# Narrow attention in a decoder kernel: scores of four heads in row tiles of 32, and a new order of work on each engine

## The edit

The four copies of the keys become two-at-a-time copies for a whole batch entry, made on GpSimd alone. A mask gmask with four columns keeps, in each of the four blocks of 32 rows, one head of 8 rows. So copy q holds heads q, 4 + q, 8 + q and 12 + q, each in its own block of 32 rows, and the four heads of a group are scored by four matmuls with 32 rows each (row tiles), each into its own bank of `ring`: first 4 x (128 queries x 128 keys), then 4 x (128 queries x 256 keys), then 4 mask matmuls over 256 columns. All four banks hold one group, so the scores of the next group wait, bank by bank, for this group's exponentials.

The order of a step changes on each engine. TensorE: scores and masks; QK, V or OT; the product; the transposes back (now into `misc`); transposes of tiles 0 and 1; OUT, X2 or GATE; transposes of tile 2. ScalarE: the evictions of QK, V or OT; the eight exponentials; the copy of the third tile of transposes (it was on VectorE); the copy of `obank`. VectorE: four minima over pairs of banks; the division by the sums; the copies of two tiles. Scores are issued one wide step later (C_AT = 66) and transposed one step after their scores (CT = 1), so that transposes, products and expert matmuls keep their wide steps.

```diff
-        CT = 2
-        tiles = [(range(0, 4), 0), (range(0, 2), 1), (range(2, 4), 1)]
-        stat_of = [0, 4, 6]
-        KR, PR = 3, 4
+        CT = 1
+        PR = 3
+        RG = P // G
+        SW = P + S
+        TU = 3
-        kzn = take([P, KR, G, S])
+        kzn = take([P, 2, G, S])
-        pr = take([P, PR, TU, 512])
+        pr = take([P, PR, G, SW])
-        C_AT = NP + 1
+        C_AT = NP + 2
-            c_extras[s0 - (3 if b < B - 1 else 2)].insert(0, ("QK", b))
-            c_extras[s0 - 1].insert(0, ("V", b))
+            c_extras[s0 - 2 - late].append(("QK", b))
+            c_extras[s0 - 2].append(("V", b))
...
 # ScalarE, narrow_step (the order after)
+                    for e in c_first[s]:
+                        kind, b = e
+                        act.wait_ge(misc_done, misc_at[e] + 1)
...
+                    if 0 <= s < NGR:
+                        if s >= PR:
+                            act.wait_ge(c_pt_done, TU * (s - PR + 1))
+                        for r in range(G):
+                            if r % 2 == 0:
+                                act.wait_ge(c_max, 2 * s + r // 2 + 1)
+                            nc.scalar.activation(pr[:, s % PR, r, 0:P], ring[:, r, 0:P], ACT.Exp, bias=nmax[:, s, r:r + 1], scale=-1.0)
+                            nc.scalar.activation(pr[:, s % PR, r, P:SW], ring[:, r, P:SW], ACT.Exp, bias=nmax[:, s, G + r:G + r + 1],
+                                                 scale=-1.0).then_inc(c_ring_free, 1)
+                    if CT <= s < NGR + CT:
+                        g = s - CT
+                        n = TU * g + 2
+                        act.wait_ge(c_pt_done, n + 1)
...
+                        nc.scalar.copy(prT[g % 2][:, 2:4, :, P:S].rearrange("p h k q -> p (h k) q"),
+                                       ptb[:, n % 2, :].rearrange("p (h q) -> p h q", q=P)).then_inc(c_pt_act, 1)
+                    if CT < s <= NGR + CT:
...
+                        nc.scalar.copy(oT4[g % 2][:, :], obank[:, 0:S]).then_inc(c_o_free, 1)
 # TensorE, narrow_step
-                            nc.tensor.matmul(ring[:, n % RING, :], qTc[:, b % 2, c * P:(c + 1) * P], kzn[:, s % KR, heads[0]:heads[0] + nh, 0:nk],
-                                             start=True, stop=True)
-                            nc.tensor.matmul(ring[:, n % RING, :].rearrange("p (h k) -> p h k", h=nh)[:, :, c * P:nk], identb[:, :],
-                                             causal[:, :].unsqueeze(1).broadcast_to([P, nh, P]), start=False, stop=True,
-                                             skip_group_check=True).then_inc(c_ring_done, 1)
+                    if 0 <= s < NGR:
+                        b, q = s // NG, s % NG
+                        pe.wait_ge(kz_pool, 2 * b + q // 2 + 1)
+                        if s == 0:
+                            pe.wait_ge(ring_free, len(ring_at))
+                        for c, cols_c in enumerate((slice(0, P), slice(P, SW))):
+                            for r in range(G):
+                                if s >= 1 and c == 0:
+                                    pe.wait_ge(c_ring_free, G * (s - 1) + r + 1)
+                                lanes = slice(RG * r, RG * (r + 1))
+                                nc.tensor.matmul(ring[:, r, cols_c], qTc[lanes, b % 2, c * P:(c + 1) * P], kzn[lanes, b % 2, q, 0:(c + 1) * P],
+                                                 start=c == 0, stop=c == 1, skip_group_check=True)
+                        for r in range(G):
+                            nc.tensor.matmul(ring[:, r, :].rearrange("p (x k) -> p x k", k=P)[:, 0:3:2, :], identb[:, :],
+                                             causal[:, :].unsqueeze(1).broadcast_to([P, 2, P]), start=False, stop=True,
+                                             skip_group_check=True).then_inc(c_ring_done, 1)
+                    for e in c_first[s]:
+                        narrow_extra(e, s)
...
+                    if 0 <= s - CT - 2 < NGR:
+                        g = s - CT - 2
+                        pe.wait_ge(c_o_free, g + 1)
+                        pe.wait_ge(misc_free, misc_at["tr", g])
+                        for c in range(CB):
+                            ins = nc.tensor.transpose(misc[:, c * P:(c + 1) * P], oT4[g % 2][:, c * P:(c + 1) * P], ident[:, :])
+                        ins.then_inc(misc_done, 1)
+                    if CT <= s < NGR + CT:
+                        narrow_tiles(s - CT, 0)
+                        narrow_tiles(s - CT, 1)
+                    for e in c_then[s]:
+                        narrow_extra(e, s)
+                    if CT <= s < NGR + CT:
+                        narrow_tiles(s - CT, 2)
 # VectorE, narrow_step
+                    if 0 <= s < NGR:
+                        for r in (0, 2):
+                            dve.wait_ge(c_ring_done, G * s + r + 2)
+                            nc.vector.tensor_reduce(nmax[:, s, r:r + 2], ring[:, r:r + 2, 0:P], AX.X, ALU.min)
+                            nc.vector.tensor_reduce(nmax[:, s, G + r:G + r + 2], ring[:, r:r + 2, P:SW], AX.X, ALU.min).then_inc(c_max, 1)
...
 # GpSimd, narrow_step
+                    if -1 <= s < NGR - 1 and (s + 1) % NG == 0:
+                        b = (s + 1) // NG
+                        pool.wait_ge(misc_free, misc_at["QK", b] + 1)
+                        if b >= 2:
+                            pool.wait_ge(c_ring_done, G * NG * (b - 1))
+                        for j in (0, 2):
+                            nc.gpsimd.tensor_tensor(kzn[:, b % 2, j:j + 2, :], kTc[:, b % 2, :].unsqueeze(1).broadcast_to([P, 2, S]),
+                                                    gmask[:, j:j + 2].unsqueeze(2).broadcast_to([P, 2, S]), ALU.mult).then_inc(kz_pool, 1)
```

More of the change, by code:

```diff
@@ L494, in narrow_step @@
                 def narrow_step(s):
[L495 to L521, removed]
+                    for e in c_first[s]:
                         kind, b = e
-                        if kind in ("QK", "V", "OT"):
-                            act.wait_ge(misc_done, misc_at[e] + 1)
+                        act.wait_ge(misc_done, misc_at[e] + 1)
                         if kind == "QK":
                             if b >= 2:
-                                act.wait_ge(kz_pool, NG * (b - 1))
+                                act.wait_ge(kz_pool, 2 * (b - 1))
                             nc.scalar.activation(kTc[:, b % 2, :], misc[:, S:2 * S], ACT.Identity, bias=col("C_bk"))
@@ new lines, in narrow_tiles @@
+                def narrow_tiles(g, u):
+                    n = TU * g + u
+                    if u == 0:
+                        pe.wait_ge(c_ring_free, G * (g + 1))
+                    if g == 0 and u < 2:
+                        pe.wait_ge(pt_free, CB * NP)
+                    elif u == 1:
+                        pe.wait_ge(c_pt_act, g)
+                    else:
+                        pe.wait_ge(c_pt_free, 2 * g + u // 2)
+                    for k in range(4):
+                        r, lo = (k, 0) if u == 0 else (2 * (u - 1) + k // 2, P + k % 2 * P)
+                        ins = nc.tensor.transpose(ptb[:, n % 2, k * P:(k + 1) * P], pr[:, g % PR, r, lo:lo + P], ident[:, :])
+                    ins.then_inc(c_pt_done, 1)
@@ new lines, in narrow_extra @@
+                def narrow_extra(e, s):
+                    kind, b = e
+                    if misc_at[e]:
+                        pe.wait_ge(misc_free, misc_at[e])
+                    xb = xn_all[:, b * S:(b + 1) * S]
+                    if s == FIRST:
+                        pe.wait_ge(loadN, 96)
+                    if kind == "QK":
+                        nc.tensor.matmul(misc[:, 0:S], C_wq[:, :], xb, start=True, stop=True)
+                        ins = nc.tensor.matmul(misc[:, S:2 * S], C_wk[:, :], xb, start=True, stop=True)
+                    for c in range(CB):
+                        xc = xn_all[:, b * S + c * P:b * S + (c + 1) * P]
+                        out = misc[:, c * P:(c + 1) * P]
+                        if kind == "V":
+                            ins = nc.tensor.matmul(out, xc, C_wv[:, :], start=True, stop=True)
+                        elif kind == "OT":
+                            if c == 0:
+                                pe.wait_ge(misc_free, misc_at["tr", NG * (b + 1) - 1] + 1)
+                            ins = nc.tensor.transpose(out, oN[:, b % 2, c, :], ident[:, :])
+                        elif kind == "OUT":
+                            if c == 0:
+                                pe.wait_ge(misc_free, misc_at["OT", b] + 1)
+                            ins = nc.tensor.matmul(out, oTn[:, b % 2, c * P:(c + 1) * P], C_wp[:, :], start=True, stop=True)
+                        elif kind == "X2":
+                            if c == 0:
+                                pe.wait_ge(c_xhat, b + 1)
+                            ins = nc.tensor.transpose(out, hat[:, CB * b + c, :], ident[:, :])
+                        elif kind == "GATE":
+                            if c == 0:
```

(21 more changed lines are left out.)

172 lines of the change are left out of this document (46 added, 126 removed).

## What the kernel has to compute

```python
q, k, v = split(h @ Wq + bq), split(h @ Wk + bk), split(h @ Wv + bv)   # (B, 16, T, 8)
att = jnp.einsum('bhqd,bhkd->bhqk', q, k) / jnp.sqrt(8.)
att = jax.nn.softmax(jnp.where(causal, att, -jnp.inf), axis=-1)
y = jnp.einsum('bhqk,bhkd->bhqd', att, v).transpose(0, 2, 1, 3).reshape(B, T, D)
x = x + (y @ Wp + bp)              # then gate, experts
```

## The kernel as it stood

| | before |
|---|---|
| median of 3 runs (lowest, highest) | 733.52 us (732.11, 734.71) |
| profiled execution, its span | 733.14 us, 731.4 us |
| busy: TensorE matmul, weight load | 677.8 us (93%), 440.8 us (60%) |
| busy: VectorE, ScalarE, GpSimd | 460.3 us (63%), 391.8 us (54%), 168.4 us (23%) |
| chain that ended last, by engine | PE 70%, DVE 17%, ACT 9%, issue 3% |
| mean granted TensorE clock | 0.992 of full speed |

### Profiler output for the unedited kernel

How to read it: one execution, slowest core, us unless ns; L and a number is a source line. 1 busy time by engine, 2 the same in 40 slices (tenths; PEclk the granted TensorE clock), 3 DMA queues, 4 the chain that set the end, 5 groups by cost and what they waited for, 6 DMA issues and landing times.

```text
span 731.4 us, 11589 instructions
## 1 busy us (share of the span) xinstructions
PE 677.8 (93%) x4032; PEld 440.8 (60%) x4032; DVE 460.3 (63%) x1276; ACT 391.8 (54%) x1099; POOL 168.4 (23%) x204
## 2 busy tenths in 40 slices
PE   6999999999899899999778889999899999999996
PEld 3666666676575675675554456556676767844544
DVE  2888685675777766868877568878423256385502
ACT  4765566855856756756635446555534335343321
POOL 1131201144146036446135044200000000000100
PEclk9999999999999999999988999999999999999999
DMA  9200000000000000000000000480000000000000
GB/s 288 79 1 1 1 1 0 1 2 0 1 1 2 1 1 2 1 1 2 1 0 2 1 1 1 129 302 1 1 1 1 0 1 1 1 0 1 0 15 14
DMA packets 12729, 15.76 MB, mean 22 GB/s; under 512 B 2169, under 2 KB 9217, under 8 KB 12289
## 3 DMA queue, kind: packets, MB, share of 16 engines
q1 hardware_dynamic: 12384, 14.88, 6.1%
q10 hardware_dynamic: 288, 0.16, 0.1%
HBM read 14.51 MB, written 0.52 MB: 21 GB/s over the span
## 4 chain that ended last, share of the span: by engine, by line
PE 70%; DVE 17%; ACT 9%; issue 3%; DMA 0%; POOL 0%; POOLq 0%; SPq 0%; DVEq 0%; ACTq 0%
PE ring L810 8%; PE ring L883 7%; PE ptb L820 7%; PE ring L690 6%; ACT arena L617 5%; PE obank L948 5%; PE ptb L936 5%; PE ring L838 5%; DVE arena L1265 4%; PE misc L902 4%; PE ring L974 3%; PE ptb L704 3%; DVE arena L1282 2%; PE misc L867 2%; PE ring L828 2%
## 5 line engine op out<-in xcount | busy, mean ns | idle before, releaser
L617 ACT ACTIVATE arena<-ring,arena 128x256 f32<-128x256 f32 x256 | 128.9, 513 | 44.5 <-DVE arena L1265 40.0
L1265 DVE TENSOR_REDUCE arena<-ring 128x4 f32<-128x1024 f32 x56 | 68.5, 1222 | 85.4 <-PE ring L883 85.4
L1243 DVE COPY arena<-ptb 128x512 f32<-128x512 f32 x128 | 81.7, 679 | 1.7 <-PE ptb L936 1.7
L883 PE MATMUL ring<-arena 64*128 64x256 f32 x512 | 74.5, 410 | 6.3 <-ACT arena L617 6.3
L1282 DVE TENSOR_SCALAR arena<-arena 128x256 f32<-128x256 f32 x256 | 80.0, 357 | 0.0
L936 PE MATMUL ptb<-ident,arena 128*128 128x128 f32 x512 | 70.3, 280 | 6.4 <-DVE arena L1243 6.4
L948 PE MATMUL obank<-arena 128*64 128x256 f32 x512 | 70.9, 398 | 0.5
L512 ACT ACTIVATE arena<-ring,arena 128x128 f32<-128x128 f32 (+1 forms) x128 | 44.9, 420 | 48.8 <-DVE arena L1116 48.7
L564 ACT ACTIVATE arena<-ring,arena 128x512 f32<-128x512 f32 x64 | 42.6, 687 | 50.2 <-PE ring L810 49.0
L936 PEld LDWEIGHTS ptb<-ident,arena 128*128 128x128 f32 x512 | 56.3, 142 | 21.4 <-issue 19.6
L883 PEld LDWEIGHTS ring<-arena 64*128 64x128 f32 x512 | 46.0, 190 | 26.0 <-issue 23.5
(11 more groups left out here) (234 smaller groups left out, 1150.5 us busy)
## 6 DMA issues: line engine op xcount, KB each, us to landing
arena<-in_M_w_dram SPq DMA_DIRECT2D x16, 256.0 KB, 3.8
arena<-in_F_h_dram SPq DMA_DIRECT2D x2, 1024.0 KB, 9.0
arena<-in_B_wkv_dram SPq DMA_DIRECT2D x1, 1024.0 KB, 10.0
arena<-in_F_w_dram SPq DMA_DIRECT2D x3, 256.0 KB, 6.6
rows<-in_rows_dram SPq DMA_DIRECT2D x1, 612.0 KB, 9.0
arena<-in_A_wv_dram SPq DMA_DIRECT2D x1, 512.0 KB, 4.6
x_res<-in_x_dram SPq DMA_DIRECT2D x1, 512.0 KB, 8.0
ctx_tok<-in_ctx_dram SPq DMA_DIRECT2D x1, 512.0 KB, 8.8
```

Source lines behind the costliest of these rows:

```text
L617: ins = nc.scalar.activation(probs[g % 4][:, c, h, :], ring[:, ring_at["S", g, h] % RING, c * S:(c + 1) * S], ACT.Exp, bias=negmax[:, i, q ...
L883: ins = nc.tensor.matmul(banks[h][:, c * S:(c + 1) * S], qs[rows_h, c * P:(c + 1) * P], kT[g % 2][rows_h, :], start=True, stop=True)
L1243: nc.vector.tensor_copy(probsT[g % 2][:, :, :, c * P:(c + 1) * P].rearrange("p h k q -> p (h k) q"), ptb[:, c, :].rearrange("p (k q) -> p ...
L1265: ins = nc.vector.tensor_reduce(dst[:, i1, q1, :, :].rearrange("p c h -> p h c"), ring[:, r:r + 2, :].rearrange("p h (c k) -> p h c k", c= ...
```

## Timing with the edit

Change in run time: -1.7%.

The changed kernel takes 721.49 us (median of 4 runs, 719.32 to 721.74), the kernel before 733.62 us in the same comparison: a ratio of 0.9829, with a 95% interval of 0.9804 to 0.9855. So 1.7% faster, 12 us; 720 was forecast. The profiled execution took 721.37 us with a span of 719.6 us.

The account below looks back on a forecast made before the run. TensorE was the bound, to be replaced by the loop through scores, minima and exponentials. Gains of 6.6 us up to group 4 and 8.0 behind it, less 1.2 for the clock, make 13.4: 720 us, range 710 to 731.

Parts of the forecast that it names:

- The score group: TensorE, one group's scores as four 32-row tiles side by side: 0.90 us instead of 2.58, ends 0.75 and 2.6.
- the serial case: Rival for TensorE's scores: row tiles take turns, scores cost 2.58 us, 20 us more in 12 steps, 740 us; chance 0.10.
- the first rival: TensorE's weight loads go one at a time: score group 1.76 us, loop 6.0, 732 us, a draw; chance 0.10.
- The ordinary step: Narrow stage, loop from one group's last exponential to the next's, through scores, masks, minima and exponentials: 5.1 us.
- Tile 2 costs nothing: Tile 2 on TensorE waits for VectorE's copy of tile 0, done at 3.9 us, just when the exponentials end (4.0).
- VectorE ahead of the next scores: Sign of a wrong forecast: VectorE, not ScalarE, stands ahead of the next group's scores.
- The extras: Last 12 narrow steps: QK evictions delay exponentials by 1.9 us, OUT on VectorE delays minima by 1.2; together 3.1.
- The drain: After the last exponential, product, transposes back, tile 0, its copy, OUT and tile 2 before the experts: 3.4 us.
- Group 4 waits for GpSimd: Group 4's scores wait for GpSimd's key copies behind its layer norm, and start at 427.2.
- The clock: TensorE idle some 3.5 us between scores of groups 0 and 1, lowering the granted clock: a loss of 1.2 us.
- a clock below 1.00 after group 2: Sign of a wrong forecast: the granted clock stands below 1.00 after group 2.
- The sum: Whole kernel: gains of 6.6 us up to group 4 and 8.0 from there, less 1.2 for the clock: 13.4.

Follow-up runs that it names:

- full_rows: Changed kernel with score matmuls over all 128 rows instead of 32, leaving out the separation of the four heads: 746.75 us, ratio 1.0167 to the kernel before.
- extra_exp: Changed kernel with one more unused 128x256 exponential on ScalarE in each of the 16 steps: 725.36 us, ratio 0.989 to the kernel before.
- extra_dve: Changed kernel with one more unused 128x256 copy on VectorE per step, between minima and division: 721.36 us, ratio 0.984 to the kernel before.
- kz_early: Changed kernel with GpSimd making a batch entry's masked keys one narrow step earlier: 716.29 us, ratio 0.9767 to the kernel before.
- kz_warm2: Changed kernel with masked keys one step earlier, 24 unused matmuls after group 0's masks and 18 behind tile 2 of step 1: 713.30 us, ratio 0.9725.
- warm: Changed kernel with 24 unused bf16 matmuls behind group 0's masks, where TensorE stands idle: 719.68 us, ratio 0.9807 to the kernel before.
- v_late: Changed kernel with the last batch entry's V projection moved from narrow step 10 to 11: 721.05 us, ratio 0.983 to the kernel before.
- evict_late: Changed kernel with ScalarE's evictions of QK, V and OT after the exponentials instead of ahead: 748.67 us, ratio 1.0193 to the kernel before.
- tr_obank: Changed kernel with the transposes back in the product's bank, ahead of the product, which waits for the division: 741.78 us, ratio 1.01 to the kernel before.
- tile2_late: Changed kernel with tile 2's transposes behind the next scores and masks, its ScalarE copy ahead of the exponentials: 726.98 us, ratio 0.9914.

## Looking back

### Why the prediction was right, point by point

- **The score group** (0.90 us): 0.87 to 1.06. Four row tiles and four weight loads run side by side, and full_rows gives the price of the serial case, 25 us, where 20 was worked out for 12 steps alone. A load of 32 rows takes 0.19 us, as long as one of 128 rows. So far the Trainium skill's page "TensorE: Matmul & The Clock Gate", section "LDWEIGHTS (loading the stationary operand)", agrees with the trace. That loads queue is not in that section; I had added it as the first rival and wrongly called it the page's rule, and the window above refutes it. The two loads in flight that I held against it were weak evidence: full_rows shows two in flight as well, where the matmuls use all rows.
- **The ordinary step** (5.1 us): 5.06 and 4.96. TensorE is no longer the bound; it waits for 0.42 and 0.55 us in these steps.
- **"Tile 2 costs nothing"** was half wrong. In the trace the chain runs over tile 2 and VectorE's copy, and TensorE's idle time ends with that copy, not with the exponentials; VectorE ahead of the next scores was a sign that I had named against me. extra_exp and extra_dve settle it: the exponentials bind by 0.1 to 0.2 us, and VectorE is just behind.
- **The extras** (3.1 us in 12 steps): the 12 steps took 65.3 us (428.96 to the last exponential's end at 494.3) instead of 64.3. Step 4 accounts for 1.2 us, through the clock (6.03 us, and 4.86 in kz_early). I hadn't seen that the last batch entry's QK and V share narrow step 10 and one bank: 7.02 us instead of 6.05. Other steps came out shorter. The drain took 4.0 instead of 3.4.
- **Group 4 waits for GpSimd** (427.2): right, with a wait of 2.47 us at 428.96. The 9.8 us from L902's second half to the keys are 9.7. kz_early confirms it.
- **The clock** (1.2 us lost once): the term that was missized most. The clock fell after 3.7, 2.3 and 2.5 us of idle, and these falls cost some 5.5 us, by kz_warm2 against the changed kernel; together with the wait for GpSimd, 8.2 us came off. The third fall comes behind group 3, and a clock below 1.00 after group 2 was another sign that I had named against me.
- **The sum**: gain forecast up to group 4, 6.6 - 1.2 = 5.4, measured 4.9; behind it 8.0, measured 6.4. Both a little high, and the tail's 0.5 made up for some. That the early part comes so close is partly luck. The clock cost 4.4 us before group 4 and not 1.2, but group 0's scores came at 395.17 and not at 397.0, as the layer norm ahead of its keys ended at 394.12 (L276 on GpSimd; 396.70 before), for which no reason was looked for; and the steps themselves, without the clock, were 0.8 us shorter than worked out.

The two other parts of the change pay too, in the sense that undoing either alone costs 20 us or more: with all of a step's extras and transposes in one scratch bank, evictions must come first, and with the products in their own bank they needn't wait for the division. In both runs slow clock is part of the price. What the third copy on ScalarE, the transposes one step after the scores and the keys on GpSimd alone bring or cost by themselves, no run shows.

### What to carry to other kernels

Row tiles of 32 made four small contractions cost 0.87 us together, a third of the 2.63 us of full_rows, here with a bank of its own for each (fewer banks were not tried). Count what follows when one group then holds all banks, since the loop over minima and exponentials replaces TensorE as the bound. When a chain of waits names one engine, lengthen it and its neighbour by a known piece each: here the engine that was not named had less slack. And look at what a queue holds ahead of a small producer: moving two GpSimd instructions by one step was worth 5 us, nearly half of what the whole rewrite brought. Count the clock, too: the first steps of a pipeline with gaps ran partly at half clock, and matmuls with no use in the first gap alone were worth 1.8 us (warm).

### What the runs showed of the hardware that was not expected

- In the fp32 score group on 32-row tiles, four weight loads are in flight together, each 0.19 us long; 16 loads and 16 passes go through in 0.87 us.
- In the changed kernel, waits of TensorE of 2.3 and 2.5 us in the early steps were followed by windows with a granted clock of 0.61 and 0.53, and of 0.67. With the first idle time filled (warm), a wait of 2.0 us out of 1.00 was still followed by 0.83 and 0.74. 24 and 18 matmuls with no use put in place of the first two waits, with the third removed, brought 1.00 in all windows from 396 to 436 us.
- The length of one wait doesn't decide it. In seven other profiles (kz_early, v_late, extra_dve, extra_exp, evict_late, tr_obank, tile2_late) the clock had fallen behind the first wait and was back at 1.00 in the window from 408 us, and the output projection behind a second wait of 2.0 to 2.9 us ran at full clock (2.02 us). In tr_obank TensorE waited for 1.2 to 2.3 us before most products, and the clock stayed at 1.00 from 408 to 480 us before it fell to 0.54. In the steady steps of the changed kernel, with waits of 0.4 to 1.3 us, it was 1.00 throughout.
